# Strips of a windowed-attention and token layer: copies of turned probabilities, keys and q stack on ScalarE, positions added on TensorE, halves of a step released in pairs

## What was changed

- Turned probabilities: both parts are now copied by ScalarE (`act_pt(..., part)`); `dve_pt` is gone.
- Keys: ScalarE copies them (`act_keys`, behind step 8); the position table is added on TensorE, as a bf16 matmul of the identity with hotA or hotB into the same bank. The tables become bf16.
- The q stack of the feed-forward is copied by ScalarE (`act_qt`), right behind q; TensorE makes it before the values instead of behind them.
- Maximum, exponentials and turns signal and wait for two heads at a time.
- The Sin table is loaded ahead of the value copies, and the sine stands ahead of the xt copy.
- VectorE: output goes before `fin1` in step 3; the second norm's scaling (`mid4c`) goes to step 3, x1b's copy to step 4, `mid6`, `fin4b` and `fin5` to step 8, the last output behind all of them.

```diff
         def pe_keys(pe, i):
-            wait(pe, "scores_read", 8 * i)
+            wait(pe, "scores_read", 16 * i)
...
-                    mm = pe.matmul(psS[2 * s + n][:, 0:NX // 2], pers["wk"][:, s, :],
-                                   flat[:, n * NX // 2:(n + 1) * NX // 2], start=True, stop=True)
+                    cols = slice(n * NX // 2, (n + 1) * NX // 2)
+                    pe.matmul(psS[2 * s + n][:, 0:NX // 2], pers["wk"][:, s, :], flat[:, cols], start=True, stop=False)
+                    mm = pe.matmul(psS[2 * s + n][:, 0:NX // 2], pers["identb"][:], hot[:, cols], start=False, stop=True)
...
         def pe_project(pe, i, ffn, fin):
...
             mm.then_inc(S["q_ready"], 1)
 
+            if ffn:
+                pe_qt(pe, i - 2, True, i)
             for w in range(2 * 2 * NPAIR):
...
-            if ffn:
-                pe_qt(pe, i - 2, True, i)
-
...
         def pe_turn(pe, i, u, part):
+            pe.wait_ge(S["probs_ready"], 16 * i + 2 * u + part + 1)
             if part:
-                pe.wait_ge(S["pt_act"], 8 * i + u + 1)
+                pe.wait_ge(S["pt_first"], 8 * i + u + 1)
...
+        def act_keys(act, i):
+            wait(act, "scores_ready", 8 * i)
+            for s in range(2):
+                act.wait_ge(S["k_ready"], 2 * i + s + 1)
+                kf = K[s][:].rearrange("p h w -> p (h w)")
+                for n in range(2):
+                    ins = act.copy(kf[:, n * NX // 2:(n + 1) * NX // 2], psS[2 * s + n][:, 0:NX // 2])
+                ins.then_inc(S["k_copied"], 1)
+
+        def act_copies(act, i, mid, ffn):
             for n in (1, 0):
...
+            if ffn:
+                act_qt(act, i - 2)
+            if mid:
+                act.activation(act_cell[:, 0:1], pers["halfpi"][:], ACT.Sin)
             wait(act, "pv_done", 8 * i)
...
+            if mid:
+                act_sin(act, i - 1, 0)
             act.wait_ge(S["xt_ready"], i + 1)
...
         def act_exp(act, i, u):
             s = u % 2
...
+            wait(act, "turned_second", 8 * i + u - 1)
+            for part in range(2):
+                act.wait_ge(S["scores_read"], 16 * i + 2 * u + part + 1)
+                for j in (2 * part, 2 * part + 1):
+                    ins = act.activation(Pr[s][:, j, :], Sm[s][:, j, :], ACT.Exp, scale=-1.0, bias=nmax[s][:, j:j + 1])
+                ins.then_inc(S["probs_ready"], 1)
+
+        def act_pt(act, i, u, part):
+            act.wait_ge(S[("turned_first", "turned_second")[part]], 8 * i + u + 1)
+            if part == 0:
+                wait(act, "pv_done", 8 * i + u - 1)
+            act.copy(PT[u % 2][:, 4 * part:4 * part + 4, :].rearrange("p w c -> p (w c)"), psT[0:HALF, :])\
+                .then_inc(S[("pt_first", "pt_second")[part]], 1)
+
+        def act_qt(act, k):
+            act.wait_ge(S["qt_ready"], k + 1)
+            act.copy(tok["qT"][:], psH[0:KST, :]).then_inc(S["qt_copied"], 1)
...
             for u in range(9):
                 if att and u >= 1:
-                    act_pt(act, i, u - 1)
-                if ffn and u < 8:
+                    act_pt(act, i, u - 1, 0)
+                if ffn and 1 <= u < 8:
                     act_relu(act, i - 2, u, 0)
+                if att and u >= 1:
+                    act_pt(act, i, u - 1, 1)
                 if att and u < 8:
                     act_exp(act, i, u)
+                if ffn and u == 0:
+                    act_relu(act, i - 2, u, 0)
                 if ffn and u < 8:
                     act_relu(act, i - 2, u, 1)
                 if mid and u == SIN_AT:
                     act_sin(act, i - 1, 1)
+            if more:
+                act_keys(act, i + 1)
...
         def dve_max(v, i, u):
             s = u % 2
-            wait(v, "probs_ready", 8 * i + u - 1)
+            wait(v, "probs_ready", 16 * i + 2 * u - 2)
...
-            ins.then_inc(S["scores_read"], 1)
...
+                if j % 2:
+                    ins.then_inc(S["scores_read"], 1)
...
             for u in range(10):
                 if att and u < 8:
                     dve_max(v, i, u)
-                if att and 1 <= u <= 8:
-                    dve_pt(v, i, u - 1)
...
                 if u == 3:
+                    if att:
+                        dve_out(v, ach, i, 0)
                     if fin:
                         dve_fin1(v, i - 3)
+                    if mid:
+                        dve_mid4c(v, mch, i - 1)
+                if u == 4:
                     if ffn:
                         dve_keep_x1b(v, i - 2)
...
-                if u == 6:
-                    if mid:
-                        dve_mid6(v, mch, i - 1)
...
-                if u == 9:
-                    if more:
-                        dve_keys(v, i + 1)
-                    if att:
-                        dve_out(v, ach, i, 3)
+                if u == 8:
+                    if fin:
+                        dve_fin4(v, fch, i - 3)
+                    if mid:
+                        dve_mid6(v, mch, i - 1)
                     if fin:
                         dve_fin4b(v, fch, i - 3)
                         dve_fin5(v, fch, i - 3)
+                if u == 9 and att:
+                    dve_out(v, ach, i, 3)
```

More of the change, by code:

```diff
@@ L503, in pe_project @@
                 mm.then_inc(S["q_ready"], 1)
-            wait(pe, "pt_dve", 8 * i)
+            wait(pe, "pt_second", 8 * i)
             for y_ in range(ROWS):
@@ L558, in pe_turn @@
                                       Pr[u % 2][:, 2 * part + n, HALF * hf:HALF * hf + HALF], pers["ident"][:])
-            mm.then_inc(S[("turned_act", "turned_dve")[part]], 1)
+            mm.then_inc(S[("turned_first", "turned_second")[part]], 1)
         def pe_values(pe, i, u):
             r, s = u // 2, u % 2
-            pe.wait_ge(S["pt_act"], 8 * i + u + 1)
-            pe.wait_ge(S["pt_dve"], 8 * i + u + 1)
+            pe.wait_ge(S["pt_first"], 8 * i + u + 1)
+            pe.wait_ge(S["pt_second"], 8 * i + u + 1)
             if s == 0:
@@ L680, in act_exp @@
             s = u % 2
[L681 to L691, removed]
+            wait(act, "turned_second", 8 * i + u - 1)
[13 more added lines that the diff above has]
+            act.copy(tok["qT"][:], psH[0:KST, :]).then_inc(S["qt_copied"], 1)
         def act_sin(act, k, n):
-            act.activation(act_cell[:, 2 * n:2 * n + 1], pers["halfpi"][:], ACT.Sin)
+            if n:
+                act.activation(act_cell[:, 2:3], pers["halfpi"][:], ACT.Sin)
             act.wait_ge(S["sin_in"], 2 * k + n + 1)
@@ L763, in flat @@
             return t[:].rearrange("p r c -> p (r c)")
-        def dve_keys(v, i):
-            wait(v, "scores_ready", 8 * i)
-            for s in range(2):
-                v.wait_ge(S["k_ready"], 2 * i + s + 1)
-                kf, hot = K[s][:].rearrange("p h w -> p (h w)"), pers["hot" + "AB"[s]][:].rearrange("p h w -> p (h w)")
-                for n in range(2):
-                    a, b = n * NX // 2, (n + 1) * NX // 2
-                    ins = v.tensor_tensor(kf[:, a:b], psS[2 * s + n][:, 0:NX // 2], hot[:, a:b], ALU.add)
-                ins.then_inc(S["k_copied"], 1)
         def dve_max(v, i, u):
             s = u % 2
-            wait(v, "probs_ready", 8 * i + u - 1)
+            wait(v, "probs_ready", 16 * i + 2 * u - 2)
             gate(v, S["scores_ready"], 8 * i + u + 1)
@@ L826, in dve_mid4b, with dve_mid4c @@
         def dve_mid4b(v, ch, k):
[L827 removed]
+            norm_root(v, ch, mvm, vm)
+        def dve_mid4c(v, ch, k):
+            norm_scale(v, ch, arg, n0, mvm, vm)
         def dve_mid5(v, ch, k):
@@ L926, in dve_step @@
                         dve_fin2(v, fch, i - 3)
-                if u == 6:
-                    if mid:
-                        dve_mid6(v, mch, i - 1)
-                    if fin:
-                        dve_fin2b(v, fch, i - 3)
+                if u == 6 and fin:
+                    dve_fin2b(v, fch, i - 3)
                 if u == 7:
```

49 lines of the change are left out of this document (21 added, 28 removed).

## The computation

```python
q = jnp.einsum('bchw,oc->bohw', x, Wq)
xp = jnp.pad(x, ((0, 0), (0, 0), (PAD, PAD), (PAD, PAD)))
k = jnp.einsum('bchw,oc->bohw', xp, Wk)
v = jnp.einsum('bchw,oc->bohw', xp, Wv)
kp, vp = _unfold(k, K, H, W), _unfold(v, K, H, W)
kh, kw = jnp.split(kp, 2, axis=1)
kp = jnp.concatenate([kh + rel_h, kw + rel_w], axis=1)
scores = (qg * kp).sum(axis=2)
attn = jax.nn.softmax(scores, axis=-1)
out = jnp.einsum('bghwn,bgchwn->bgchw', attn, vp)
...
a = x.reshape(B, S, NUM_HEADS, N_QUBITS) + theta
cp = jnp.cumprod(jnp.cos(a), axis=-1)
x1 = _layernorm(x + attn, gamma1, beta1)
q = jnp.cos(phi) * jnp.cos(x1[..., :N_QUBITS])
h = jax.nn.relu(jnp.einsum('bsq,fq->bsf', q, w1) + b1)
ffn = jnp.einsum('bsf,ef->bse', h, w2) + b2
return _layernorm(x1 + ffn, gamma2, beta2)
```

## Where the time went without the edit

| | us |
|---|---|
| Median of 3 runs | 4670.56 (4658.18 to 4680.04) |
| The profiled execution | 4701.51 |
| Its span | 4699.8 |
| TensorE busy in the span | 3743.0 (80%) |
| VectorE | 3051.4 (65%) |
| ScalarE | 2282.4 (49%) |
| POOL | 460.7 (10%) |
| Strips, from the first strip load to the last but few | 138 to about 2600 |

### One profiled run, no edit

How to read it: one execution, slowest core, us unless ns; L and a number is a source line. 1 busy time by engine, 2 the same in 40 slices (tenths; PEclk the granted TensorE clock), 3 DMA queues, 4 the chain that set the end, 5 groups by cost and what they waited for, 6 DMA issues and landing times. The chain is left out here.

```text
span 4699.8 us, 147249 instructions
## 1 busy us (share of the span) xinstructions
PE 3743.0 (80%) x60297; PEld 2800.7 (60%) x60297; DVE 3051.4 (65%) x9857; ACT 2282.4 (49%) x4236; POOL 460.7 (10%) x645
## 2 busy tenths in 40 slices
PE   0798888989888988898895323499999989989756
PEld 0566666767667666676674311277777667767531
DVE  4467777777777776777775452377777767767531
ACT  0245445454454544445442112277777767757521
POOL 1100101001001010100100110011111111111100
PEclk9778888888889888888886556699999999989875
DMA  7100000000000000000001347633333343353459
GB/s 273 41 9 18 23 11 23 16 18 22 11 23 23 11 22 11 23 13 21 22 6 39 73 100 189 151 72 73 73 75 77 75 90 67 72 92 74 85 152 253
DMA packets 262340, 296.54 MB, mean 63 GB/s; under 512 B 129917, under 2 KB 196109, under 8 KB 256325
## 3 DMA queue, kind: packets, MB, share of 16 engines
q1 hardware_dynamic: 261777, 289.42, 24.3%
q0 software_dynamic: 32, 0.00, 0.0%
HBM read 155.85 MB, written 133.52 MB: 62 GB/s over the span
## 5 line engine op out<-in xcount | busy, mean ns | idle before, releaser
L1754 DVE COPY cm_W<-cm_ring 128x512 f32<-128x512 f32 x1472 | 956.1, 692 | 293.8 <-PE cm_ring L1623 280.8
L1713 ACT COPY cm_W<-cm_ring 128x512 f32<-128x512 f32 x1472 | 933.7, 700 | 328.9 <-PE cm_ring L1623 328.2
L1643 PE MATMUL cm_Zp<-cm_W,cm_X 128*16 128x128 f32 x23552 | 815.5, 275 | 30.1 <-issue 29.4
L622 PE MATMUL st_psF<-k_w2T,st_h 128*128 128x128 f32 x4096 | 704.8, 328 | 0.0
L622 PEld LDWEIGHTS st_psF<-k_w2T,st_h 128*128 128x128 f32 x4096 | 615.8, 231 | 87.2 <-issue 86.9
L1643 PEld LDWEIGHTS cm_Zp<-cm_W,cm_X 128*16 128x16 f32 x23552 | 582.1, 97 | 129.6 <-issue 47.2
L1623 PE MATMUL cm_ring<-cm_V,cm_M 54*128 54x128 f16 x11776 | 511.1, 220 | 67.6 <-DMA cm_M<-mrows 42.3
L557 PE MATMUL st_psT<-k_ident,st_Pr 128*98 128x128 f32 x2048 | 408.7, 334 | 146.9 <-ACT st_Pr L685 110.2
L1623 PEld LDWEIGHTS cm_ring<-cm_V,cm_M 54*128 54x128 f16 x11776 | 346.8, 95 | 260.7 <-issue 211.6
L685 ACT ACTIVATE st_Pr<-st_Sm,st_nmax 128x196 f32<-128x196 f32 x1024 | 384.3, 447 | 207.8 <-DVE st_nmax L781 200.5
L557 PEld LDWEIGHTS st_psT<-k_ident,st_Pr 128*98 128x98 f32 x2048 | 273.1, 155 | 260.2 <-ACT st_Pr L685 150.8
(11 more groups left out here) (294 smaller groups left out, 4316.8 us busy)
## 6 DMA issues: line engine op xcount, KB each, us to landing
st_strip<-xn_strips SPq DMA_DIRECT2D x32, 746.0 KB, 4.2
cm_Y<-y_bins SPq DMA_DIRECT2D x46, 512.0 KB, 4.0
zd<-cm_Zs SPq DMA_DIRECT2D x184, 128.0 KB, 4.0
cm_Zt<-zd SPq DMA_DIRECT2D x46, 512.0 KB, 3.6
yinv<-cm_Yi SPq DMA_DIRECT2D x46, 512.0 KB, 3.0
xn_strips<-pr_xpad SPq DMA_DIRECT2D x32, 490.0 KB, 9.9
cm_M<-mrows SPq DMA_DIRECT2D x48, 288.0 KB
y_bins<-fw_y SPq DMA_DIRECT2D x32, 384.0 KB
```

What stands on the lines that cost most here:

```text
L622: mm = pe.matmul(psF[:, r * P:(r + 1) * P], h[:, f, r * P:(r + 1) * P], tok["w2T"][:, f, :], start=(f == 0 and r == 0), stop=(f == FT - 1) ...
L1643: mm = pe.matmul(Zp[32 * j:32 * j + 16, s // 4, P * (s % 4):P * (s % 4) + P], X[unit % 2][:, n, r, 1 - w:3 - w].rearrange("d v s b -> d (v ...
L1713: act.copy(w_part(r, 2 * k + n, 1), ring[n][:, 1, :].rearrange("d (s c) -> d c s", c=2 * BINS))\
L1754: v.tensor_copy(w_part(r, 2 * k + n, 0), ring[n][:, 0, :].rearrange("d (s c) -> d c s", c=2 * BINS))\
```

## On the chip

Change in run time: -3.7%.

The changed kernel takes 4493.4 us (median of 4 runs, 4474.08 to 4532.06) against 4671.69 us before (4658.18 to 4680.04): a ratio of 0.9631, 95% interval 0.956 to 0.9703 (the quotient of the medians is 0.9618). The forecast was 4533 us, so the change brought 178 us where 138 were expected. The profiled execution is the slowest of the four (4532.06 us, span 4530.4), 39 us above the median.

What follows compares the result with a forecast made beforehand. TensorE, with its waits and low clock, was taken to bound the strips. Terms summed to 66.3 us at full clock, 68.6 with low clock, against 73.35: 138 us less over 29 strips, median 4533 us (range 4445 to 4640, eight in ten).

Steps and rivals of the forecast that it cites:

- What bounds the kernel: In the strips: TensorE is the engine to shorten, 65.1 us of work in 73.35, lengthened by waits and low clock.
- Positions: Four bf16 matmuls of 490 columns added to TensorE's path per strip: +0.9 us (bounds 0.9 and 1.3).
- The exponential and maximum waits: TensorE's waits inside the steps for exponentials and score maxima go entirely: -3.7 and -0.7 us per strip.
- The table switch: Steps 5 to 6, around Sin: TensorE waits 1.9 us for copied turned probabilities, replacing 0.8 us.
- The last rectification and the start: Hidden matmuls wait for rectifications in five steps, +1.5 us; at the strip start 3.4 us replaces 2.9, +0.5.
- five waits of 0.3 us: Hidden matmul waits for a step's last rectification, in four steps without second w2 group and in step 3: +1.5 us.
- The clock: Low-clock time per strip falls from about 20.5 us to about 7, two stretches (start, step 6), costing 2.3 us.
- The sum: 66.3 us per strip at full clock, 68.6 with the low clock, 4.75 less; 138 us over 29 strips.
- Clock stays low: Rival: small added waits keep TensorE's clock low, strips take 76.4 us, 4759 us in all; chance 0.11.
- Late VectorE: Rival: last output 3 us late, sine's input misses ScalarE, strip 71.2 us, 4608 us in all; chance 0.15.
- More is gained: Rival: 0.3 us waits vanish, only the start falls to low clock, strip 66.0 us, 4457 in all; chance 0.13.
- Reloads: Rival: copies want the Exp table, 2 more loads, 2.6 us, strip 71.2 us, 4608 us in all; chance 0.03.

Runs made afterwards that it cites:

- e5: Changed kernel with dummy zero matmuls, ten in the wait at the strip start and five in that of step 6: 4439.84 us, ratio 0.9465.
- e9: Kernel before with dummy matmuls where it waits, twelve behind the scores of step 0 and nine behind step 7: 4612.75 us, ratio 0.9886.
- e1: Changed kernel with maxima, exponentials and turns again releasing all four heads at once: 4550.3 us, ratio 0.9715.
- e3: Kernel before with both parts of the turned probabilities copied by ScalarE, nothing else: 4550.6 us, ratio 0.9689.
- e2: Kernel before with only the signalling for two heads at a time: 4571.69 us, ratio 0.9751.
- e4: Changed kernel with part 1 of the turned probabilities copied by VectorE again: 4612.62 us, ratio 0.9816.
- e12: Changed kernel with step 0's first rectification ahead of its exponentials and five dummy matmuls in each of two waits: 4412.34 us, ratio 0.9451.
- e8: Changed kernel with positions added by VectorE again, without the position matmuls and ScalarE's key copies: 4566.33 us, ratio 0.9727.

## Afterwards

### Why the prediction was right, point by point

**What bounds the kernel.** Held: TensorE with its waits and its clock. e5 and e9 show the clock's part directly, since added work in the waits shortens the time.

**Positions.** +0.9 forecast, +0.82 measured.

**The exponential and maximum waits.** -3.7 and -0.7 forecast; -3.3 (0.44 stay) and -0.7 measured. The reason given was pairs and VectorE's queue together, and for the wait that holds: with one of the two alone, 2.8 us (e1) and 2.2 us (e3) of exponential waits are left, or 1.6 us for VectorE's copy (e2). For the time either alone does most, since it is the longest pieces that go.

**The table switch.** 1.9 us forecast in place of 0.8; 1.3 at that place, 1.5 with the short ones. In the strip from 1172.79 on, the turn comes 6.87 us after the one before it where 7.2 were forecast, and TensorE's own work between them takes 5.57 us where 5.3 were. The 0.6 us matter more than they look: e4 shows what 1.9 us there would have cost in clock.

**The last rectification and the start.** This is the term that was mis-sized: +1.5 and +0.5 were forecast. The q stack's 2.89 us went; in their place stand 3.03 us for rectifications, of which 2.49 are the start, and 0.24 for values. Less the 0.09 that hidden tiles waited for rectifications before, that is +0.3 for both terms, not +2.0. I had added ScalarE's durations, 0.59, 1.50 and 0.59, and the rows above show that neighbours in its queue overlap by 0.09 to 0.11 us each. In the step from 1193.97 on, the last rectification ends 3.15 us after turn 1 starts, not 3.37, and TensorE comes back to the hidden matmul after 3.20, not 3.1: the 0.3 us wait is gone. Of the five waits of 0.3 us that I foresaw none came; one of 0.54 us did, in step 1. The value copies are shorter too, four in 2.11 us. The Trainium skill states this in ScalarE: Activation LUTs, "What ACT_TABLE_LOAD costs": back-to-back activations overlap by about 93 ns. The trace agrees (1.50 us of exponentials, the next start 1.41 us on), and shows nearly the same for copies (0.08 us between value copies).

**The clock.** 20.5 us per strip at the low level were to become 7; they became 9.4 (0.14 of 67.32). Saved time: 3.7 to 4.7 us by the two slopes, 4.5 forecast. The size is near, the places are not. I had two low stretches, at the start and at step 6. Behind step 6 the clock never falls, and it did not fall there before the change either (1.15 us of wait). It falls behind the start in all 26 strips, and in 11 of them a second time a little later, behind the waits of step 1. In five of these it stays low for much longer, and the strip takes 72 to 75 us. So the forecast 7 us are near the measured 9.4 in part by luck. Two statements of mine also disagree: 7 us of 68.6 are a grant of 0.95, and I wrote "near 0.90"; it is 0.93.

**The sum.** At full clock the strip came out 1.7 us better than forecast (waits 8.2 to 5.3, positions +0.82, so -2.1 where -0.4 was forecast), the clock between 0.8 us worse and 0.2 better; strips are 67.32, not 68.6, and 1.3 x 29 = 37 us. The profiled execution is 31 us better than forecast (4532, not 4563): these 37, less the 6.5 us by which what follows the strips took longer. The median is 40 us better (4493, not 4533), since it lies 39 us below the profiled execution and not 31.

**The rivals.** "Clock stays low" did not happen, for the two longest waits inside the steps went. The rule of the Trainium skill that I weighed there (TensorE: Matmul & The Clock Gate, "A second HAM failure mode", on short idle moments repeated often) is borne out in part. In e5 and e12 the clock falls behind two waits of 0.54 us, with no longer one in the strip. But e1 has 1.9 us more of short waits per strip, and its grant over the whole execution, 0.876 to 0.890, is no lower than the changed kernel's 0.876 to 0.889. "Late VectorE" did not happen, with 2.2 us of cover (1.9 forecast); e8 shows its mechanism and its price, when the key additions are put back. "More is gained" is what happened in kind: the 0.3 us waits vanished in slack, and only the start and the step behind it fall to the low clock. At 4493 us the result lies 40 us from the forecast and 36 from this rival (4457), because the low clock at the start lasts longer than the one stretch that the rival allowed. "Reloads" is out: the value copies follow the Sin load without another load.

### What to carry to other kernels

Price a wait on TensorE twice, once for its length and once for what the clock loses behind it. The sum of the waits does not tell the second price: in this kernel e1 had more waits and no lower clock, e4 the same sum and a lower one. So look for the place where the clock falls, and first at the longest wait: a copy, a table load or a rectification moved past it may be worth more than its own duration. If two edits attack the same wait, expect less than their sum: here 2.5% and 3.1% alone, 3.7% with all parts together. Where engines pass buffers in a ring, add starts to starts from the timeline, not durations.

### What the runs showed of the hardware that I had not expected

Dummy matmuls whose moving operand is all zeros keep the granted clock at 1.00 in 23 of 26 strips (e5). A low stretch can go on for long after the waits ahead of it. Four stretches of the 74.67 us strip:

```profile
1110.00:1116.00 6.00, 4.92 (x39) 3.51 (x38) 3.24 (x26) 3.54 (x8) 0.00 (x0) 0.78 0.00 0
1116.00:1137.00 21.00, 20.86 (x190) 14.15 (x190) 9.30 (x47) 10.95 (x24) 0.00 (x0) 0.50 0.00 0
1137.00:1140.00 3.00, 3.00 (x17) 2.27 (x17) 0.00 (x0) 1.16 (x3) 0.00 (x0) 0.66 0.00 0
1140.00:1143.00 3.00, 3.00 (x59) 2.15 (x58) 1.47 (x7) 2.97 (x7) 0.00 (x0) 1.00 0.00 0
```

From 1116 to 1137 us TensorE is busy for 20.86 of 21.00 us and has half its clock all the time; its last wait of over 0.6 us, the 2.49 us at the start, had ended at 1107.01. The clock had fallen behind that wait and come back; then two waits of 0.54 us end at 1113.28 and 1114.46, and at 1115.2 it falls for the long stretch:

```profile
1113.28 0.64 PE L558 MATMUL st_psT<-k_ident,st_Pr 128*98 128x128 f32 x4 [0.54 <-ACT st_Pr L701]
1114.46 0.39 PE L613 MATMUL st_psH<-k_qT,k_w1s 54*128 54x512 bf16 x1 [0.54 <-ACT st_h L735]
```

By 1140 the clock is back, with the same kind of work. All five strips of 72 to 75 us have this form.

The same program falls into repeating cycles of strip lengths (64.9 to 66.8, then 71.8 or 74.6 us). The same two waits stand in strips where the second fall is short or does not come, so why some strips hold the clock low for long stays open. The mean grant of a whole execution, 0.876 in the slowest of the changed kernel and 0.889 in the fastest, goes with the 1.3% between them; the strips of only one of these executions were traced.
